# A two-layer convolution kernel: single-precision channel mixing, the sine term applied to transposed columns, and halo products in array pieces

### Which function is being tuned?

```python
# x: (16, 16, 512, 512) float32; _gn is a group norm with 8 groups
def _L0_conv_ref(x, w_experts, bias, fc_w, fc_b):
    routing = jax.nn.softmax(x.mean(axis=(2, 3)) @ fc_w.T + fc_b, axis=1)
    kernels = jnp.einsum('bn,noihw->boihw', routing, w_experts)          # 3x3, one set for each image
    xp = jnp.pad(x, ((0, 0), (0, 0), (1, 1), (1, 1)), mode='reflect')
    ...   # each image convolved with its own kernels
    return out + bias[None, :, None, None]
def _L1_conv_ref(x, w_real, w_imag, b_real, b_imag):
    X = jnp.fft.rfftn(x, axes=(-2, -1))
    ...   # complex 3x3 convolution of X with zero padding, plus the complex bias
    return jnp.fft.irfftn(Y, axes=(-2, -1))
x = x + _L0_conv_ref(_gn(x), ...)
x = x + _L1_conv_ref(_gn(x), ...)
```

### What does the change do?

Three things change. First, in the mixing stage the half-precision splits go: `columns` multiplies single-precision strips by single-precision weights. One product of the plain strip has 128 columns and gives two kinds of result, the plain one and the one that belongs to the sine; a second one, with 64 columns, adds the cosine product to the plain one. VectorE no longer multiplies by the sine ahead of the product: after it, `add_sines` adds the sine part, scaled by a value for each partition, to the copied columns. The result has its own buffers, three slots of two banks, of which one is shared by successive strips. Second, the residual is no longer added in `unfold`: GpSimd adds a scaled identity to each strip's plain weights after they are loaded, and the constant term is added in the first strip's `unfold`. Third, the halo products of two strips are made together as four products of 48 rows and 32 columns at different places of the array, in place of one 96-row product with 128 columns for each strip; the halo is loaded for pairs of strips.

```diff
-        x16 = xparts[:].bitcast(F16).rearrange("k v t (h a b c) -> k v t h a b c", h=2, a=2, b=2)
         xn = xparts[:, :, 0].rearrange("k v (a b c) -> k v a b c", a=2, b=2)
+        xc = xparts[:, :, 1].rearrange("k v (a b c) -> k v a b c", a=2, b=2)
...
-        wplain = wring[:, :, 0:NW]
-        w16 = whalf[:, :, 2 * NW:6 * NW].rearrange("k v (t h a n) -> k v t h a n", t=2, h=2, a=2)
-        wmix = whalf[:, :, 2 * NW:6 * NW].rearrange("k v (t h n) -> k v t h n", t=2, h=2)
+        w3 = wring[:, :, 0:3 * NW].rearrange("k v (t n a) -> k v t n a", t=3, a=2)
         wedge = whalf[:, :, 6 * NW:6 * NW + P]
-        tcols = sb("tcols", [P, 2, 8, P])
+        tcols = sb("tcols", [P, 2, 2, 4, P])
...
-        tps = ctx.enter_context(nc.psum_tensor("tps", [P, 4 * W], F32))
+        tps = ctx.enter_context(nc.psum_tensor("tps", [P, 6 * W], F32))
         cps = [tps[:, W * i:W * (i + 1)] for i in range(4)]
-        pstat = ps("pstat")
-        pf = ps("pf")
+        tslots = tps[:].rearrange("k (z q t m) -> k z q t m", z=3, q=4, t=2)
+
+        def slot(v, p):
+
+            return 1 if p else 2 * v
+
+        def two_kinds(z, q, sg):
+
+            region = tps[:, W * (2 * z) + HW2 * q + 2 * sg:W * (2 * z + 2)]
+            return bass.AP(tensor=region.tensor, offset=region.offset,
+                           ap=[list(region.ap[0]), [P + 2 - 4 * sg, 2], [4, 2 * C], [1, 2]])
+        pstat = tps[:, 4 * W:5 * W]
+        pf = tps[:, 5 * W:6 * W]
...
+                                sp.wait_ge(s["halo_done"], b * (NS // 2) + it * 2 + u // 2 - 1)
+                                settle(sp)
+                            inner = x[b, :, D * i + D - 1:D * i + D + 1] if isinstance(i, int) else x[b, :, bass.ds(D * i + D - 1, 2)]
+                            if first and u == 0:
+                                outer = x[b, :, 1:2 * D + 1:2 * D - 1]
+                            elif last and u == UN - 2:
+                                outer = x[b, :, W - 2 * D - 1:W - 1:2 * D - 1]
+                            else:
+                                outer = x[b, :, bass.ds(D * i - 1, 2, 2 * D + 1)]
+                            for half, rows in ((0, outer), (64, inner)):
+                                for t in range(3):
+                                    sp.dma_start(halo[half + C * t:half + C * (t + 1), u // 2, :, 3 - t:3 - t + W],
+                                                 rows).then_inc(halo_loaded[u // 2], 16)
...
+                pool.wait_ge(s["r_ready"], b + 1)
                 settle(pool)
+                with pool.Fori(0, IT) as it:
+                    for u in range(UN):
+                        pool.wait_ge(w_loaded[u], (b * IT + it + 1) * 16)
+                        settle(pool)
+                        nc.gpsimd.tensor_tensor(w3[:, u, 0, :, 0], w3[:, u, 0, :, 0], back[:], ALU.add).then_inc(
+                            s["w_ready"], 1)
...
                 def conv_turn(it):
                     for u in range(UN):
                         k = b * NS + it * UN + u
-                        if u == 1 and it:
-                            sum_rows(it - 1, start=it == 1)
                         if u % 2 == 0:
                             pe.wait_ge(s["edges_ready"], b * (NS // 2) + it * 2 + u // 2 + 1)
                         pe.wait_ge(s["fold_done"], k + 1)
-                        for t in range(3):
-                            nc.tensor.matmul(cps[u], wc[:, t], xs[:, u // 2, u % 2, t:t + W], start=t == 0, stop=False)
-                        nc.tensor.matmul(cps[u], wh[:], halo[0:96, u // 2, u % 2, 2:2 + W],
-                                         start=False, stop=True).then_inc(s["conv_done"], 1)
+                        nc.tensor.matmul(cps[u], wc[:, 0], xs[:, u // 2, u % 2, 0:W], start=True, stop=False)
+                        if u % 2:
+                            for w in (u - 1, u):
+                                for r in range(2):
+                                    rows = slice(64 * ((w + r) % 2), 64 * ((w + r) % 2) + 48)
+                                    nc.tensor.matmul(cps[w][96 * r:96 * r + 32], wh[rows, 32 * r:32 * r + 32],
+                                                     halo[rows, w // 2, r, 2:2 + W], start=False, stop=False)
+                            for w in (u - 1, u):
+                                one = nc.tensor.matmul(cps[w], wc[:, 1], xs[:, w // 2, w % 2, 1:1 + W], start=False,
+                                                       stop=False)
+                                if w == u - 1:
+                                    one.then_inc(s["halo_done"], 1)
+                                nc.tensor.matmul(cps[w], wc[:, 2], xs[:, w // 2, w % 2, 2:2 + W], start=False,
+                                                 stop=True).then_inc(s["conv_done"], 1)
+                                if w == 0 and it:
+                                    sum_rows(it - 1, start=it == 1)
...
-                def columns(k, u, count):
+                def columns(k, u):
 
                     v = u % 2
-                    pe.wait_ge(s["x_ready"], k + 2)
-                    pe.wait_ge(w_loaded[u], count)
-                    pe.wait_ge(s["t_copied"], k + 1)
+                    pe.wait_ge(s["x_ready"], k + 1)
+                    pe.wait_ge(s["w_ready"], k + 1)
+                    pe.wait_ge(s["t_mixed"], 2 * k + 1)
+                    if u == 1:
+                        pe.wait_ge(s["g1_fh"], b + 1)
+                    for turn in range(2):
+                        if turn:
+                            pe.wait_ge(s["t_half"], 4 * k + 4)
+                        tiles = [(q, (q + turn) % 2) for q in (0, 2, 1, 3)]
+                        for sg in range(2):
+                            for q, p in tiles:
+                                rows = slice(32 * q, 32 * q + 32)
+                                nc.tensor.matmul(two_kinds(slot(v, p), q, sg), xn[rows, v, sg, p], w3[rows, u, 0:2], start=True,
+                                                 stop=False)
+                            for q, p in tiles:
+                                rows = slice(32 * q, 32 * q + 32)
+                                plain = tslots[:, slot(v, p), q, 0].rearrange("k (n s a) -> k n s a", s=2, a=2)[:, :, sg]
+                                last = nc.tensor.matmul(plain, xc[rows, v, sg, p], w3[rows, u, 2], start=False, stop=True)
+                                if sg and not turn:
+                                    last.then_inc(s["t_half"], 1)
+                    last.then_inc(s["t_done"], 1)
+
+                def rows_back(k, u):
+
+                    v = u % 2
+                    yb = ybank[v]
+                    pe.wait_ge(s["t_mixed"], 2 * k + 4)
+                    pe.wait_ge(s["yp_ready"], k + 1)
+                    tall = tcols[:, v].rearrange("k p q (n s a) -> k p (q n) s a", s=2, a=2)
                     for sg in range(2):
                         for p in range(2):
-                            for q in range(4):
-                                rows = slice(32 * q, 32 * q + 32)
-                                o = W * q + 4 * C * (2 * sg + p)
-                                nc.tensor.matmul(tps[:, o:o + 4 * C], xn[rows, v, sg, p], wplain[rows, u],
-                                                 start=True, stop=False)
-                            for t in range(2):
-                                for n, (hs, hmv) in enumerate(PAIRS):
-                                    for q in range(4):
-                                        rows = slice(32 * q, 32 * q + 32)
-                                        o = W * q + 4 * C * (2 * sg + p)
-                                        last = nc.tensor.matmul(tps[:, o:o + 4 * C], x16[rows, v, 1 + t, hs, sg, p],
-                                                                wmix[rows, u, t, hmv], start=False,
-                                                                stop=(t, n) == (1, 2))
-                    last.then_inc(s["t_done"], 1)
-
-                def rows_back(k, u):
-
-                    v = u % 2
-                    yb = ybank[v]
-                    pe.wait_ge(s["t_copied"], k + 2)
-                    pe.wait_ge(s["yp_ready"], k + 1)
-                    for m in range(4):
-                        nc.tensor.matmul(yb[:, m * P:(m + 1) * P], tcols[:, v, 2 * m], idm[:], start=m == 0, stop=False,
-                                         is_transpose=True)
+                            m = 2 * sg + p
+                            nc.tensor.matmul(yb[:, m * P:(m + 1) * P], tall[:, p, :, sg, 0], idm[:], start=m == 0, stop=False,
+                                             is_transpose=True)
                     for sg in range(2):
                         for p in range(2):
                             o = (2 * sg + 1 - p) * P
-                            nc.tensor.matmul(yb[:, o:o + P], tcols[:, v, 2 * (2 * sg + p) + 1], hm[:, sg, p],
```

(128 more changed lines are left out.)

78 lines of the change are left out of this document (34 added, 44 removed).

### What does the profiler show before the change?

How to read it: one execution, slowest core, us unless ns; L and a number is a source line. 1 busy time by engine, 2 the same in 40 slices (tenths; PEclk the granted TensorE clock), 3 DMA queues, 4 the chain that set the end, 5 groups by cost and what they waited for, 6 DMA issues and landing times.

```text
span 9496.4 us, 427241 instructions
## 1 busy us (share of the span) xinstructions
PE 8253.4 (87%) x157090; PEld 5301.7 (56%) x157090; DVE 8209.8 (86%) x25336; ACT 5554.7 (58%) x13698; POOL 386.9 (4%) x1701
## 2 busy tenths in 40 slices
PE   2989889898898988979889798898989889798898
PEld 0474664746547465564655646556474564746547
DVE  6898888978889788897988989888898888988889
ACT  1384664846648365483755737557384664846648
POOL 2000000000000000000000000000000000000000
PEclk9999999999999999999999999999999999999999
DMA  5354453544435444454444544445454453544433
GB/s 154 106 139 122 113 134 104 143 121 117 129 105 143 120 116 129 107 141 120 118 126 109 136 117 126 127 112 134 111 134 125 112 134 105 143 122 113 130 97 93
DMA packets 743209, 1160.24 MB, mean 122 GB/s; under 512 B 108488, under 2 KB 250616, under 8 KB 742728
## 3 DMA queue, kind: packets, MB, share of 16 engines
q1 hardware_dynamic: 742856, 1155.14, 46.0%
HBM read 877.88 MB, written 276.82 MB: 122 GB/s over the span
## 4 chain that ended last, share of the span: by engine, by line
PE 48%; DVE 36%; issue 11%; DVEq 2%; DMA 2%; SPq 1%; ACT 1%; POOL 0%; ACTq 0%; POOLq 0%
PE tps L432 28%; PE tps L433 9%; DVE xparts L971 7%; DVE yp L783 6%; DVE xparts L973 5%; DVE acc L961 4%; DVE acc L966 3%; DVE acc L965 3%; PE pj L418 3%; DVE bst L761 2%; DVE acc L960 2%; DVE halo L788 1%; PE tps L508 1%; PE pf L486 1%; PE tps L515 1%
## 5 line engine op out<-in xcount | busy, mean ns | idle before, releaser
L432 PE MATMUL tps<-xs,wc 128*128 128x512 f32 x6144 | 2849.7, 599 | 36.5 <-POOL halo L353 36.4
L508 PE MATMUL tps<-wring,xparts 32*128 32x64 f32 x32768 | 1896.8, 295 | 862.9 <-DVE xparts L973 838.4
L508 PEld LDWEIGHTS tps<-wring,xparts 32*128 32x128 f32 x32768 | 1535.9, 188 | 1254.5 <-DVE xparts L973 892.5
L592 ACT ACTIVATE yp<-tps 128x256 f32<-128x256 f32 x1024 | 649.3, 634 | 2421.6 <-PE tps L433 2421.6
L432 PEld LDWEIGHTS tps<-xs,wc 128*128 128x128 f32 x6144 | 1143.7, 190 | 1613.0 <-issue 1612.2
L515 PE MATMUL tps<-wring,xparts 32*128 32x64 f16 x98304 | 1691.6, 190 | 27.9 <-issue 27.7
L515 PEld LDWEIGHTS tps<-wring,xparts 32*128 32x128 f16 x98304 | 1646.0, 104 | 31.4 <-issue 31.1
L663 ACT ACTIVATE tcols<-tps 128x1024 f32<-128x1024 f32 x1024 | 1034.6, 1010 | 111.0 <-PE tps L515 108.7
L621 ACT ACTIVATE xparts<-acc 128x512 f16<-128x512 f32 x1024 | 645.4, 630 | 716.8 <-DVE acc L961 716.8
L433 PE MATMUL tps<-halo,wh 96*128 96x512 f32 x2048 | 1049.2, 593 | 0.0
L859 DVE SCALAR_TENSOR_TENSOR x<-tps,sm,yp 128x256 f32 x1024 | 495.6, 484 | 592.9 <-ACT yp L592 454.1
(11 more groups left out here) (200 smaller groups left out, 11801.3 us busy)
## 6 DMA issues: line engine op xcount, KB each, us to landing
xs<-in_x SPq DMA_DIRECT2D x2048, 256.0 KB, 3.7
out<-halo SPq DMA_DIRECT2D x1024, 256.0 KB
halo<-in_x SPq DMA_DIRECT2D x3072, 64.0 KB, 2.6
wring<-wj_scratch SPq DMA_DIRECT2D x1024, 128.0 KB, 4.0
wj_scratch<-wring SPq DMA_DIRECT2D x64, 128.0 KB, 2.3
x<-in_d_all SPq DMA_DIRECT2D x1, 1152.0 KB
x<-in_e_main SPq DMA_DIRECT2D x1, 576.0 KB
tr<-in_trig SPq DMA_DIRECT2D x1, 256.0 KB
```

What stands on the lines that cost most here:

```text
L432: nc.tensor.matmul(cps[u], wc[:, t], xs[:, u // 2, u % 2, t:t + W], start=t == 0, stop=False)
L508: nc.tensor.matmul(tps[:, o:o + 4 * C], xn[rows, v, sg, p], wplain[rows, u], start=True, stop=False)
```

### How long did it take before?

| what | value |
|---|---|
| median of three runs | 9505.16 us |
| profiled execution, time / span | 9498.18 us / 9496.4 us |
| PE busy | 8253.4 us (87%), 157090 instructions |
| DVE busy | 8209.8 us (86%), 25336 instructions |
| ACT busy | 5554.7 us (58%), 13698 instructions |
| POOL busy | 386.9 us (4%), 1701 instructions |
| chain that ended last | PE 48%, DVE 36%, issue 11% |
| mean granted TensorE clock | 0.971 of full speed |

### What was expected?

The prediction took TensorE (PE) to bound convolution and VectorE (DVE) mixing. It summed 9505 - 770 - 410 = 8325 us, added some for late edges to reach 8350 us, and gave a range of 8060 to 8760 us.

### What happened to the run time?

The kernel now needs 2.7% more time.

The changed kernel takes 9758.89 us (9750.9 to 9761.77), against 9501.32 us for the kernel before on the same chip: a ratio of 1.027, with a 95% interval of 1.0252 to 1.0288. It is slower by 258 us, where 1155 us less were predicted.

A forecast was written before the change was run, and what follows sets the result against it.

The forecast's parts named there:

- 770 us off for mixing: Mixing: 0.75 us less a strip, at 3.8 us, times 1024 strips, gives 770 us less.
- 410 us for convolution: Convolution: 0.4 us less a strip from halo pieces running side by side, 410 us less in all.
- The step that failed: Mixing: TensorE (PE) keeps the way back, has fewer but longer products, and is left at 3.64 us a strip.
- fewer but longer products: Mixing, TensorE: fewer but longer products were taken to leave its time unchanged at 3.64 us a strip.
- its case to the other side: Halo pieces run serially, adding 1.02 us a strip; dearer single-precision columns halve mixing's 770 us; about 10160 us; slower had 0.05.
- the loop of columns, copy and sine addition: Mixing: columns, copy, sine addition and next columns form one loop through the shared slot; a reason for taking 3.8 us.
- the case to the other side that the prediction named for them: Convolution: the four halo pieces run one after another, adding 1.02 us a strip; slower overall had 0.05.
- 0.4 of the 0.5 us: Convolution: side-by-side halo pieces save 0.5 us a strip, of which 0.4 us counts.
- VectorE's 3.1 us a strip: Convolution: VectorE (DVE) work of 3.1 us a strip, against 3.7 us a strip then, was given as limiting the saving.
- a halo product, 1.02 us: Convolution: the halo product was priced at 1.02 us a strip, 1049.2 us in total.
- About 3.4 us a strip: Mixing: VectorE (DVE) work comes to about 3.4 us a strip after the change.
- forecast 3.8 us a strip: Mixing: strip time taken as 3.8 us, 0.75 us less, with three engines close and one loop through the shared slot.

### Why was the prediction wrong?

The prediction took 770 us off for mixing and 410 us for convolution. Measured were +494 us (16 images times 324.9 less 294.0) and -227 us (16 times 224.7 less 238.9).

**The main cause: weight loads that read at 16-byte steps.** The step that failed said that TensorE "keeps the way back" and could be left at its 3.64 us a strip. The way back kept its products, but the change had reordered the columns it reads: plain and sine kind and two halves are interleaved, so that the 128 elements of a stationary operand lie 16 bytes apart. The load of such an operand takes 327 ns in place of 192 for the cosine products, and the way back, up to its edge product, 2.44 us in place of 1.39. That is 1.05 us a strip, some 1075 us of TensorE's work over 1024 strips, more than the whole gain that mixing was to bring. TensorE became the limit with 5.08 us a strip, where VectorE had set 4.59.

Two edits show it. With the elements next to each other the load was back at 192 ns and the kernel took 9247.39 us, although the sine additions became slower by that edit. With the elements 8 bytes apart and the same arithmetic, the sine additions cut into halves, the load fell to 197 ns and the kernel took 9135.10 us, 0.9621 of the kernel before: with the way back mended the change is faster, not slower. In a run with three steps in one kernel the loads took 191 ns (neighbours), 197 ns (8 bytes) and 327 ns (16 bytes). The Trainium skill states the rule in "Advanced Engine Details and Errata", section SBUF Cachelines: the on-chip memory is read in lines of 16 bytes, and it takes at least two hits on a line to hide the access latency. By that rule, 8 bytes are free and 16 bytes are not for four-byte elements; for the cosine products the trace agrees, with 197 and 327 ns. For the transposes it does not: their loads took 141 ns with neighbours, 210 ns at 8 bytes and 208 ns at 16, so that 8-byte steps still cost the way back 0.14 us a strip (1.53 against 1.39 us).

**The second term: single-precision columns.** The prediction counted "fewer but longer products" as even. The columns went from 1.92 to 2.33 us, 0.41 us a strip or 420 us. With the sine kind left out of the first product, half its width, they still took 2.34 us: width costs nothing here. A break of about 0.34 us between the two turns (0.51 less 0.17 us) is in the trace and would be most of the rise. The rest is put down to weight loads, 64 single-precision ones (187 ns mean, against 102 ns for the half-precision ones of before, of which there were 96 beside 32 single), but no run took the break or the loads away, so this share of the cause is argued and not shown. The prediction had named the cost itself: its case to the other side took half of mixing's gain, 385 us, away for dearer products in the columns. That half of it came about, near that size, and the forecast time left it out.

The Trainium skill's "Perfetto Trace Analysis", section Identifying the Most-Contended Engine, says that TensorE's headroom is judged by its share of the peak rate and by the busy share of the weight loads, and not by that of the products. PEld, the weight loads, rose from 35.47 to 43.12 of 50 us in mixing as TensorE became the limit, which agrees with it. In convolution TensorE had work all the time with PEld at 16.77 us, so the weight loads alone do not show every limit; the share of the peak rate was not worked out.

**What lies behind, once that is mended.** The prediction named the loop of columns, copy and sine addition, and allowed about 0.16 us for it (3.8 less 3.64). It did not see a second way: the next weights are loaded in a queue behind a store that waits for a finished strip. With the elements 8 bytes apart TensorE waited 118.5 us for weights and 130.1 us for sines; with the store moved behind the next image's load in that queue, so that this load no longer stood between the store and the next weights, they fell to 25.5 and 34.9 us, and the kernel took 8956.98 us, 178 us less. The waits for the sines shrank too, though nothing was done to the sine additions, so a part of them came from the queue. So the queue is shown as a limit of the mended kernel; it was none in the kernel as changed, where TensorE hardly waited for another engine in mixing.

**The halo products: right mechanism, wrong size.** The pieces run side by side, as forecast; the case to the other side that the prediction named for them, pieces one after another, did not happen. That only 0.4 of the 0.5 us would count was put down to VectorE's 3.1 us a strip, but against the 3.7 us of before these leave 0.6 us of room, so the cut did not follow from them. And the saving was read from the busy time of a halo product, 1.02 us, which overlaps its neighbours; its step was 0.86 us. Four pieces take 0.99 us for two strips, and the other products take 0.03 us more each (3.54 us for four, after, against 2.58 us for three), so the steady strip gained 0.27 us in place of 0.4, and 0.22 us by the stage's mean: 227 us in place of 410. Longer waits for the edge columns (59.5 us in place of 36.4 over the execution) are a part of that rest; the other part was not followed up.

**What was right:** VectorE. About 3.4 us a strip were forecast; 33.25 of 50 us at 5.08 us a strip are 3.38. It was off the limit in the kernel as changed, so that this brought nothing there.

**A sum that no run stands behind.** The 8957 us of the kernel with 8-byte steps and the moved store, less the 420 us of the columns and the 183 us that convolution fell short, give 8354 us, close to the forecast 8350. A version without these two costs was not tried, and the moved store is no part of the change, so the agreement may be luck and does not bear out the forecast 3.8 us a strip.

### What carries over to other kernels?

A change that interleaves results to save copies also changes how the next engine reads them: look up every reader of a moved layout, and keep the elements of a single-precision stationary operand next to each other, or at least two of them in each 16 bytes, which here was enough for the cosine products but not for the transposes. A product that "keeps" its count is not a product that keeps its time; and short products with a load each are not priced by their columns alone: here half the width left their time as it was. Take the worth of a product from the distance between starts in the timeline, since the busy time of pipelined products overlaps.

### What did the runs show of the hardware?

- Single-precision weight loads of 128x128 for the cosine products: 191 to 192 ns with neighbouring elements, 197 ns at 8-byte steps, 327 ns at 16-byte steps. For the transposes: 141, 210 and 208 ns.
- 64 or 128 streamed columns in half of the products on 32-row pieces made no difference to the columns' time (2.34 and 2.33 us) while each product came with a load of its own.
- Four products of 48 rows and 32 columns of 512 elements at four places of the array took 0.99 us together, against 0.86 us for one of 96 rows and 128 columns.
- A VectorE addition of 512 elements that writes at a step of 512 bytes took 1120 ns, against 747 ns for neighbours.
